# Products with the identity between the steps of a threshold search

### What is the reference?

```python
topw, topi = jax.lax.top_k(probs, K)                 # K = 2 of E = 8
topw = topw / (topw.sum(-1, keepdims=True) + 1e-06)
order = jnp.lexsort((-fw, fe))                       # by expert, then by falling weight
rank = jnp.arange(N * K) - starts[se]
keep = rank < capacity                               # capacity = 1.25 * N / E = 1280, N = 8192
disp = jnp.zeros((E, capacity + 1, D), x.dtype).at[se, pos].set(xf[st])
...
eo = jnp.einsum('ecf,efd->ecd', jax.nn.silu(g) * u, wd)
out = jnp.zeros_like(xf).at[st].add(contrib)
```

### What does the change do?

TensorE gets products of the identity with itself, written to a PSUM tensor `spare` that nothing reads: 40 at the start of route, 10 behind the third product of each of the 15 steps, and 10 behind the transposes of the codes.

```diff
+BUSY_BEFORE, BUSY_IN_STEP = 40, 10
...
         bank = ctx.enter_context(nc.psum_tensor("flip", [P, 4 * P], F32))
+        spare = ctx.enter_context(nc.psum_tensor("spare", [P, P], F32))
...
         @block.tensor
         def _(pe):
+            def keep_busy(n):
+
+                for _ in range(n):
+                    nc.tensor.matmul(spare[:], ident[:], ident[:], start=True, stop=True)
+
+            keep_busy(BUSY_BEFORE)
             pe.wait_ge(fw_ready, 1)
...
                 pe.wait_ge(counted, i + 1)
                 nc.tensor.matmul(total[:, 0:2], same_expert[:], count[:], start=False, stop=True, skip_group_check=True
                                  ).then_inc(totalled, 1)
+                keep_busy(BUSY_IN_STEP)
             pe.wait_ge(class_counted, 1)
...
             last.then_inc(flipped, 1)
+            keep_busy(BUSY_IN_STEP)
```

### What does the profiler show before the change?

One profiled execution on the slowest core, in us unless ns is written; L12 is line 12 of the kernel. 1 busy time (PEld: TensorE's weight loads), 2 busy tenths in 40 slices (PEclk: granted clock), 3 DMA queues, 4 the chain that ended last, 5 costly groups with the idle time before them and its releaser, 6 DMA issues. The chain is left out here.

```text
span 2697.9 us, 44389 instructions
## 1 busy us (share of the span) xinstructions
PE 2392.2 (89%) x14152; PEld 1861.8 (69%) x14152; DVE 2097.4 (78%) x2860; ACT 1756.8 (65%) x2991; POOL 1800.4 (67%) x877
## 2 busy tenths in 40 slices
PE   6799999999999999999999987636999999999991
PEld 2466766766766766666666655535988989889991
DVE  0599999999999999999999999685546556556544
ACT  2678888888888888897898896531334334334334
POOL 0788988988988988888888899321434434434524
PEclk9899999999999999999999999957999999999995
DMA  2111211111211111121121111111122122122116
GB/s 69 39 45 60 70 59 63 63 64 64 63 64 57 67 60 65 57 70 65 56 71 64 55 64 55 39 47 67 34 73 67 35 75 65 35 76 64 34 21 255
DMA packets 84403, 169.87 MB, mean 63 GB/s; under 512 B 8480, under 2 KB 52000, under 8 KB 84144
## 3 DMA queue, kind: packets, MB, share of 16 engines
q1 hardware_dynamic: 68784, 145.72, 15.8%
q0 software_dynamic: 15360, 20.98, 4.5%
HBM read 130.49 MB, written 36.18 MB: 62 GB/s over the span
## 5 line engine op out<-in xcount | busy, mean ns | idle before, releaser
L388 POOL TENSOR_TENSOR dbu<-du,b_all 128x2048 f32<-128x2048 f32 x256 | 1161.2, 4544 | 120.4 <-DVE hst L600 120.3
L468 ACT ACTIVATE da<-delta,a_neg 128x512 f32<-128x512 f32 x1008 | 692.0, 691 | 163.3 <-DVE hst L600 146.5
L600 DVE TENSOR_TENSOR_SCAN hst<-da,dbu 128x512 f32<-128x512 f32 x504 | 590.2, 1209 | 111.3 <-POOL dbu L388 79.6
L600 DVE TENSOR_TENSOR_SCAN hst<-da,carry,dbu 128x512 f32<-128x512 f32 x504 | 618.7, 1268 | 27.6 <-ACT da L468 26.2
L1501 PE MATMUL gu<-x_part,w_part 128*128 128x384 f32 (+1 forms) x2304 | 497.4, 364 | 10.2 <-issue 8.6
L1501 PEld LDWEIGHTS gu<-x_part,w_part 128*128 128x128 f32 x2304 | 411.0, 192 | 42.4 <-issue 12.2
L698 PE MATMUL hd<-ident,hst 128*128 128x128 f32 x2048 | 322.9, 280 | 91.5 <-DVE yacc L555 69.8
L698 PEld LDWEIGHTS hd<-ident,hst 128*128 128x128 f32 x2048 | 232.3, 142 | 236.3 <-issue 107.9
L555 DVE SCALAR_TENSOR_TENSOR yacc<-hd,c_tok,yacc 128x512 f32<-128x512 f32 x512 | 373.7, 730 | 18.7 <-PE hd L698 16.3
L635 PE MATMUL gen<-xT,w_u 128*128 128x512 f32 x768 | 373.5, 600 | 15.6 <-DVE w_u L540 13.0
L1438 ACT ACTIVATE silu<-gu 128x384 f32<-128x384 f32 (+1 forms) x192 | 101.3, 528 | 437.1 <-PE gu L1501 360.7
(11 more groups left out here) (205 smaller groups left out, 2878.1 us busy)
## 6 DMA issues: line engine op xcount, KB each, us to landing
b_all<-b_rows SPq DMA_DIRECT2D x128, 512.0 KB, 3.6
xT<-in_xT SPq DMA_DIRECT2D x16, 514.0 KB, 5.1
x_rows<-in_x SPq DMA_DIRECT2D x16, 512.0 KB, 4.9
x_dram<-x SPq DMA_DIRECT2D x16, 512.0 KB, 3.0
acc_dram<-x SPq DMA_DIRECT2D x16, 512.0 KB, 4.4
w_raw<-in_wg SPq DMA_DIRECT2D x8, 1024.0 KB
w_raw<-in_wu SPq DMA_DIRECT2D x8, 1024.0 KB
w_raw<-in_wd SPq DMA_DIRECT2D x8, 1024.0 KB
```

The source lines that it names most:

```text
L388: nc.gpsimd.tensor_tensor(dbu[DBU[n]][:], du[parity][:], b_n, ALU.mult).then_inc(dbu_ready, 1)
L468: nc.scalar.activation(da_bank[t % 2][:], delta[parity][:, t, :], ACT.Exp, scale=a_neg[:, t, n:n + 1]).then_inc(da_ready, 1)
L600: nc.vector.tensor_tensor_scan(hst[DBU[n]][:, t, :], decay[:], dbu[DBU[n]][:, t, :], initial, ALU.mult, ALU.add).then_inc(scanned, 1)
```

### How long did it take before?

| what | us |
|---|---|
| median time of three runs | 2704.83 |
| the profiled execution, its own time | 2699.68 |
| its span | 2697.9 |
| TensorE, busy over the span | 2392.2 (89%) |
| VectorE, busy over the span | 2097.4 (78%) |
| route begins (TensorE's last product of attention ends at 1755.35) | 1756.2 |
| `fw` written, TensorE's first transposes of it | 1774.6 |
| first read of `total` | 1779.77 |
| last read of `total` | 1824.20 |
| transposes of the codes (1.11 us) begin | 1830.62 |
| last VectorE instruction of route ends | 1832.99 |
| first VectorE instruction of experts | 1833.54 |
| first list read | 1843.11 |
| first gate and up product | 1854.48 |

### What happened to the run time?

The edit hardly moved the run time (+0.18%).

The kernel takes 2709.82 us with the change (median of 33 runs, 2705.06 to 2714.8) against 2704.99 us before (33 runs, 2701.02 to 2708.66). The ratio is 1.0018 with a 95% interval of 1.0013 to 1.0023: 4.8 us longer, 3.5 to 6.2 by that interval. The time lies in the forecast range of 2700 to 2713 us and, by its median, within 0.2% of the time before, but the forecast was 0.7 us longer and not 4.8.

The account below looks back on a forecast made before the run. It took VectorE's threshold search, a dependent chain of fifteen steps, as the bound. Search about +2 us, savings and the last ten behind it, net about +1 on 2704.8; predicted 2705.5 us, range 2700 to 2713.

Parts of the forecast that it names:

- the 40 are free: Ahead of the search: the forty run about 5 us slowly, end near 1768, before the weights arrive at 1774.6, costing nothing.
- the first ten in a step run at half clock: Start of the threshold search: the first ten added products run slowly, lengthening the search by about 3.5 us, once.
- the forecast's own terms: First slow step of the search: 5 us plus 1.5 for three sums, against a step of 2.7.
- one rise: TensorE's granted clock before the change: under unbroken work it rose 5.1 us after 1854.48.
- a step at full clock needs 2.9 to 3.1 us of TensorE: Later search steps: 2.2 to 2.4 us for ten added products plus 0.66, with TensorE never idle.
- twelve steps at full clock gain 0.15 us each: Later search steps: a sum faster by 0.3 us, nearly eaten by TensorE's work, saves 0.15 in each of 12.
- the last transposes save 0.45 us and the list 1.5 us: Behind the search: transposes save 0.45 us; the first list's 64 products, 6.16 us at half clock, save 1.5 us.
- the one fall that the forecast had read: TensorE's granted clock before the change: it fell within 5 us of idling from 1742.66.
- the last ten hold the stage's end for 0.9 us: Behind the last transposes: the last ten added products hold the stage's end about 0.9 us longer than VectorE would.
- The strongest counter-case: Search: the clock never rises, each step takes 10 x 0.5 + 1.5 us on TensorE, about 2750 us; slower 0.20.

### Why was the prediction right in its range and wrong in its sum?

The search for the threshold is a chain of 15 steps: VectorE and ScalarE count, TensorE sums the counts, VectorE reads the sum and makes the next limits. The main cause of the longer time: the added products ran at half clock in the three places where something waited for them. The 40 ahead of the search raised TensorE's granted clock, but TensorE then rested 6.8 us and it fell to 0.50 again. The first two tens took 4.4 and 4.1 us at that clock, and the sums behind them came late: these two steps took 5.44 and 4.69 us instead of 2.64 and 2.72. The ten behind the last transposes held the end of the stage for another 2.7 us. With 72 products ahead and 8 more behind the first transposes, so that the clock stayed at 1.00, and none behind the last transposes, the kernel took 2700.04 us against 2701.00 for the kernel before, run beside it, and the search ended 67.77 us after the start of its stage (route), where it was 67.99 before the change and 72.21 with it.

Point by point:

- That the 40 are free and that the clock falls again behind them: right. They filled 11.6 us, the first transposes came when they had come before, and the clock fell 3.8 us into the rest.
- That the first ten in a step run at half clock, once, for about +3.5 us: the mechanism was right, the size wrong (the forecast's own terms, 5 + 1.5 - 2.7, make 3.8). It was forecast from one rise, read as 5.1 us after work began (5.3 us by finer stretches of the same trace). Under the 40 the rise took 5.2 us, but in the search it came 9.75 us after unbroken work began (1785.21 to 1794.96), so the second ten was slow too. Measured +2.8 and +2.0. It was no accident of one execution: with 40 or 62 products and none behind the last transposes, these steps took 5.43 and 4.53, and 5.43 and 4.57 us. The Trainium skill (TensorE: Matmul & The Clock Gate, section What's actually happening) says that the number of slow products at a start varies from run to run. The traces bear that out only in part: the rise took 4.8 to 5.3 us ahead of the search, in five traces, and 9.4 to 9.75 us in it, in three; it varied more by place than by run, and one observed rise was no figure to plan with. Why it takes longer in the search isn't shown.
- That a step at full clock needs 2.9 to 3.1 us of TensorE: right, 2.90 us where nothing else was slower.
- That twelve steps at full clock gain 0.15 us each, 1.8 in all, against 0.3 lost in the last: wrong, and this is the step that failed by its mechanism. All steps behind the second together gained 0.55 us, and the last lost nothing (3.17 us instead of 3.16). The forecast took VectorE's wait for the sum as the link that ends a step; it was GpSimd's 1.26 us subtraction on a piece of the first expert's weights, behind which VectorE's next operation, on three numbers, was held to 0.67 us before and 0.88 after. With that subtraction moved behind the next limits and nothing else changed the steps fell from 3.16 to 2.72 us at half clock and the kernel to 2700.71 us against 2705.18. The Trainium skill (SBUF — State Buffer, section SBUF: two separate sides) says that VectorE in some modes and GpSimd share a pair of ports and that whoever has it keeps it for the whole instruction; the ends of the two operations, 0.03 us apart, agree.
- That the last transposes save 0.45 us and the list 1.5 us: wrong, both took as long as before (1.12 and 6.19 us against 1.11 and 6.16). For this the clock had to outlast the rests of TensorE before them, 3.65 and 3.67 us long; the one fall that the forecast had read came about 4.5 us into a rest. Here the clock fell 1.9 us into the rest before the transposes and 3.2 us into the one before the list.
- That the last ten hold the stage's end for 0.9 us: right that they hold it; it was 2.7 us, since they took 4.4 us at half clock and not 2.3. Alone, without any other product, they delayed the next stage by 2.8 us. What they cost at full clock wasn't run.
- The sum was +2 in the search and -1 behind it, about +1 in all, put down as 0.7. The trace shows +4.2 and +2.7, both terms missed in the same direction. That the time still lay in the range is owed to its width, 13 us around a forecast effect of 0.7 us, and not to the working.

The strongest counter-case, a clock that never rises in the search and about 2750 us, did not happen: from the third ten on the clock was 1.00.

What stays open: route is 6.9 us longer in the one trace of the kernel after, and the median of 33 runs is 4.8 us longer (3.5 to 6.2). In the eight traces the time from the first gate and up product to the first instruction of the last norm varies from 801.6 to 806.6 us, and the start of route from 1756.2 to 1762.5, without order in what was changed. Whether the 2 us come back there, or whether other executions see an earlier rise, isn't shown: only one execution of each kernel has a trace. The same holds for the kernel with 72 and 8 products ahead, six in a step and the subtraction moved: it was 6.2 us shorter to the start of experts in its trace and 2.6 us in its median, with an interval that includes no change at all.

### What carries over to other kernels?

Work that is added to keep a clock up must leave no long rest before the stretch it is meant for (here 0.7 us did no harm and 2.05 us lost the clock), and must be short at the slow clock too if anything queues behind it; otherwise it makes the first steps slower than it can ever make the later ones faster. Before paying for a faster engine, find which operation ends the step: a tiny operation that takes three times its usual time beside another engine's work is that sign. And where all engines leave a stage together, added work behind an engine's last useful instruction is paid from the moment the others are done.

### What did the runs show of the hardware?

- The granted clock fell 3.8, 1.9 and 3.2 us into three rests of TensorE in the kernel after, and 2.1 us after a rest of 2.05 us began in the one with 62 products ahead; before the change it had fallen about 4.5 us into one. It rose after 5.2, 5.1 and 9.75 us of unbroken work in the kernel after. Neither can be planned to better than a few us from these runs.
- A float32 product of 128x128 by 128 columns costs 0.23 us in a row of them at full clock and 0.44 at half (ten in 2.3 and 4.4 us).
- With six products a step the clock was 1.00 in a stretch of 13.8 us, TensorE busy for 12.6 of them; later in the search it fell around a rest of 2.0 us.
- A VectorE operation on three numbers per partition took 0.23 us alone, and 0.50 to 1.03 us beside GpSimd's subtraction, whose end it followed by 0.02 or 0.03 us. The two counts on 128x512 took 0.74 us with that subtraction beside them and without it.
